# A patch embedding in plain float32 with 21 products of 128 rows instead of split float32 with 28 columns of 84 rows

### Which function is being tuned?

```python
patches = X.reshape(B, C, 8, 28, 8, 28)            # B = 64, C = 3
patches = patches.transpose(0, 2, 4, 1, 3, 5).reshape(B, 64, 3 * 28 * 28)
tokens = jnp.einsum('bpi,hi->bph', patches, W) + b # HID = 128
tokens = jnp.concatenate([cls, tokens], axis=1)
h = tokens * pos_embed[None, :, :]
...
h = h + attn(layernorm(h))
h = h + ffn(layernorm(h))
```

### Which lines change?

The pixels and the patch weights are no longer split: each column is multiplied once, with both operands in plain float32. A group's 28 columns are arranged as seven pieces of three "main" columns in partitions 0 to 83 plus one "extra" column, whose 84 rows are copied in three blocks of 28 into partitions 96 to 123 beside the three main columns; the weights are laid out alike. So a piece is three products of 128 rows. The ring has four places. VectorE copies all mains and the extras of pieces 2 and 5, ScalarE the other extras. The loads of groups 2 to 7 are written out one by one instead of in a hardware loop, and the experts' weights are split before the last group.

```diff
+PQ = 3
+NPC = PATCH // CK
+MAIN = PQ * NPC
+X0 = 3 * P // 4
+RING = 4
...
-        ring_hi = sb("ring_hi", [P, 2, CK * GT], F32R)
-        ring_lo = sb("ring_lo", [P, 2, CK * GT], F32R)
+        ring = sb("ring", [P, RING, PQ, GT])
+        w_patch = sb("w_patch", [P, NPC, PQ, HID])
...
+        def chunk_rows(q):
+            return min(P // 4, ROWS - q * (P // 4))
+        def by_vector_too(p):
+            return p in (2, 5)
+        def main_columns(u, p):
+            return x_chunk[0:ROWS, u, :, p * PQ:(p + 1) * PQ]
+        def ring_columns(n):
+            return ring[0:ROWS, n % RING].rearrange("p q t -> p t q")
+        def extra(eng_copy, g, p, ready):
+            n = g * NPC + p
+            for q in range(PQ):
+                a, r = q * (P // 4), chunk_rows(q)
+                ins = eng_copy(ring[X0:X0 + r, n % RING, q], x_chunk[a:a + r, g % 2, :, MAIN + p])
+            ins.then_inc(ready, 1)
...
-            with sp.Fori(1, NG // 2) as i:
-                for u in range(2):
-                    sp.wait_ge(low_parts_ready, (i * 2 + u - 1) * NCK)
-                    load_images(sp, i * 2 + u, u)
+            for g in range(2, NG):
+                sp.wait_ge(mains_ready, (g - 1) * NPC)
+                sp.wait_ge(extras_by_scalar, extras_before((g - 1) * NPC, False))
+                sp.wait_ge(extras_by_vector, extras_before((g - 1) * NPC, True))
+                load_images(sp, g, g % 2)
...
-                        act.activation(hi_chunk[0:ROWS, r], x_chunk[0:ROWS, u, :, k * CK:(k + 1) * CK], ACT.Copy
-                                       ).then_inc(high_parts_ready, 1)
...
+            for g in range(NG):
+                act.wait_ge(images_loaded[g % 2], (g // 2 + 1) * X_LOADED)
+                for p in range(NPC):
+                    n = g * NPC + p
+                    if by_vector_too(p):
+                        continue
+                    if n >= RING:
+                        act.wait_ge(pieces_used, n - RING + 1)
+                    extra(copy, g, p, extras_by_scalar)
+                if g == NG - 2:
+                    expert_weights_high_parts()
...
-                dve.tensor_tensor(lo_chunk[0:ROWS, r], x_chunk[0:ROWS, u, :, k * CK:(k + 1) * CK],
-                                  hi_chunk[0:ROWS, r].bitcast(F32), ALU.subtract).then_inc(low_parts_ready, 1)
...
+            for g in range(NG):
+                dve.wait_ge(images_loaded[g % 2], (g // 2 + 1) * X_LOADED)
+                for p in range(NPC):
+                    n = g * NPC + p
+                    if n >= RING:
+                        dve.wait_ge(pieces_used, n - RING + 1)
+                    dve.tensor_copy(ring_columns(n), main_columns(g % 2, p)).then_inc(mains_ready, 1)
+                    if by_vector_too(p):
+                        extra(dve.tensor_copy, g, p, extras_by_vector)
+                    if g and p == 2:
+                        tokens(g - 1, (g - 1) % 2)
+                if g == NG - 2:
+                    expert_weights_low_parts()
+            tokens(NG - 1, 1)
...
-                        for j in range(CK):
-                            for w in (w_hi, w_lo):
-                                a = (k * CK + j) * HID
-                                ins = pe.matmul(ps[:, u, :], w[:, a:a + HID], ring_hi[:, r, j * GT:(j + 1) * GT],
-                                                start=(k == 0 and j == 0 and w is w_hi), stop=False)
...
+            def group(g):
+                if g >= 2:
+                    pe.wait_ge(tokens_ready, g - 1)
+                for p in range(NPC):
+                    n = g * NPC + p
+                    pe.wait_ge(mains_ready, n + 1)
+                    if by_vector_too(p):
+                        pe.wait_ge(extras_by_vector, extras_before(n + 1, True))
+                    else:
+                        pe.wait_ge(extras_by_scalar, extras_before(n + 1, False))
+                    for q in range(PQ):
+                        ins = pe.matmul(ps[:, g % 2, :], w_patch[:, p, q], ring[:, n % RING, q],
+                                        start=(p == 0 and q == 0), stop=(p == NPC - 1 and q == PQ - 1))
+                    ins.then_inc(pieces_used, 1)
```

More of the change, by code:

```diff
@@ L113, in build @@
         arena = sb("arena", [P, 2 * XG + E * HID + HID])
-        ring_hi = sb("ring_hi", [P, 2, CK * GT], F32R)
-        ring_lo = sb("ring_lo", [P, 2, CK * GT], F32R)
-        w_hi = sb("w_hi", [P, PATCH * HID + 4 * HID], F32R)
-        w_lo = sb("w_lo", [P, PATCH * HID + 4 * HID], F32R)
+        ring = sb("ring", [P, RING, PQ, GT])
+        w_patch = sb("w_patch", [P, NPC, PQ, HID])
+        ring_hi = sb("ring_hi", [P, 2, GT + P], F32R)
+        ring_lo = sb("ring_lo", [P, 2, GT + P], F32R)
+        w_hi = sb("w_hi", [P, E * HID + E + 4 * HID], F32R)
+        w_lo = sb("w_lo", [P, E * HID + E + 4 * HID], F32R)
         h = sb("h", [P, NT * HID])
@@ L133, in build @@
         b_col, ct_col, p0_col, hc_col, eps_col = (cols[:, i:i + 1] for i in range(5))
-        WP0 = PATCH * HID
+        WP0 = E * HID + E
         x_raw = arena[:, 0:2 * XG].rearrange("p (s n) -> p s n", s=2)
@@ L194, in build @@
         patch_weights_turned = sem("patch_weights_turned")
-        patch_weights_high = sem("patch_weights_high")
-        patch_weights_low = sem("patch_weights_low")
+        patch_weights_by_scalar = sem("patch_weights_by_scalar")
+        patch_weights_by_vector = sem("patch_weights_by_vector")
         toeplitz_rows_stored = sem("toeplitz_rows_stored")
         toeplitz_copies_stored = sem("toeplitz_copies_stored")
[L199 to L202, removed]
+        mains_ready = sem("mains_ready")
+        extras_by_scalar = sem("extras_by_scalar")
+        extras_by_vector = sem("extras_by_vector")
+        pieces_used = sem("pieces_used")
         tokens_ready = sem("tokens_ready")
@@ L241, in build, with turned_columns @@
         CLS_BANK = PR_BANKS[3]
+        w_columns = w_patch[:].rearrange("p m q f -> p (m q) f")
+        def turned_columns(b):
+            return ps[:, b % WT_BANKS, :].rearrange("p (k f) -> p k f", f=HID)
         def load_images(eng, g, slot):
@@ L280, in build, with extras_before @@
         x_chunk = x_raw.rearrange("p s (t j) -> p s t j", j=PATCH)
-        hi_chunk = ring_hi[:].rearrange("p r (j t) -> p r t j", j=CK)
-        lo_chunk = ring_lo[:].rearrange("p r (j t) -> p r t j", j=CK)
+        def chunk_rows(q):
[12 more added lines that the diff above has]
+            ins.then_inc(ready, 1)
+        def extras_before(n, vector):
+            v = sum(by_vector_too(m % NPC) for m in range(n))
+            return v if vector else n - v
         h_b = h[:, 0:NG * GT].rearrange("p (n t) -> p n t", t=GT)
@@ L288, in build @@
         EW_BANKS = [2, 3, 4, 7]
+        SW0 = 2 * ST * TOK
         def by_vector(n, k):
@@ L301, in tokens_of @@
             return h_b[:, n - 1] if n else h_cls
-        LAST = NG * NCK
         bs = stat[:, 0:30].rearrange("p (k n) -> p k n", n=6)
@@ L1023, in _ @@
             sp.wait_ge(prepared_by_tensor, T_F0)
-            sp.wait_ge(patch_weights_low, NCK)
+            sp.wait_ge(patch_weights_by_scalar, 3)
+            sp.wait_ge(patch_weights_by_vector, 3 + 2 * PQ)
             sp.wait_ge(toeplitz_rows_stored, 16)
@@ L1055, in _ @@
         def _(pool):
[L1057 to L1060, removed]
+            pool.memset(w_patch[HV:P], 0.0).then_inc(rings_zeroed, 1)
+            for r in range(RING):
+                pool.memset(ring[HV:P, r], 0.0).then_inc(rings_zeroed, 1)
             def zero_slot(q, half):
@@ L1066, in zero_slot @@
                             ).then_inc(toeplitz_blocks_zeroed, 1)
-            pool.wait_ge(rings_zeroed, 6)
-            pool.wait_ge(low_parts_ready, (NG - 1) * NCK)
+            pool.wait_ge(rings_zeroed, 1 + RING)
+            pool.wait_ge(mains_ready, (NG - 1) * NPC)
+            pool.wait_ge(extras_by_scalar, extras_before((NG - 1) * NPC, False))
+            pool.wait_ge(extras_by_vector, extras_before((NG - 1) * NPC, True))
             for half in (1, 0):
@@ L1106, in _ @@
             act.activation(cols[:, 5:6], eps_col, ACT.Sqrt)
-            act.wait_ge(rings_zeroed, 6)
-            for b in range(NCK):
+            act.wait_ge(rings_zeroed, 1)
+            for b in (0, 2, 4):
                 act.wait_ge(patch_weights_turned, b + 1)
-                act.activation(w_hi[0:ROWS, b * GT:(b + 1) * GT], ps[0:ROWS, b % WT_BANKS, :], ACT.Copy
-                               ).then_inc(patch_weights_high, 1)
+                act.activation(w_columns[0:ROWS, b * CK:(b + 1) * CK], turned_columns(b)[0:ROWS], ACT.Copy
+                               ).then_inc(patch_weights_by_scalar, 1)
             act.wait_ge(prepared_by_vector, V_MID)
@@ L1145, in _ @@
[L1145 to L1152, removed]
@@ L1155, in _, with expert_weights_high_parts @@
-            act.wait_ge(high_parts_used, LAST)
-            act.wait_ge(low_parts_used, LAST)
+            def expert_weights_high_parts():
```

(73 more changed lines are left out.)

### What does the profiler show before the change?

One profiled execution on the slowest core, in us unless ns is written; L12 is line 12 of the kernel. 1 busy time (PEld: TensorE's weight loads), 2 busy tenths in 40 slices (PEclk: granted clock), 3 DMA queues, 4 the chain that ended last, 5 costly groups with the idle time before them and its releaser, 6 DMA issues.

```text
span 561.7 us, 6268 instructions
## 1 busy us (share of the span) xinstructions
PE 412.9 (74%) x1925; PEld 308.9 (55%) x1925; DVE 456.7 (81%) x656; ACT 356.1 (63%) x411; POOL 138.5 (25%) x181
## 2 busy tenths in 40 slices
PE   2457776777687778687766655988549889999994
PEld 1335453555465556555443333988537566677653
DVE  5459996999799998999888784325699989999996
ACT  2289996999799979999398887002224634443431
POOL 8000000000000000050204320002663446676565
PEclk9869998999989998999888775999959989999999
DMA  7969465727574666637300000477000000000001
GB/s 246 230 178 240 111 195 156 200 77 195 147 198 127 173 170 177 192 158 142 49 1 1 1 0 1 76 121 105 4 0 1 2 19 20 15 5 20 20 19 40
DMA packets 78096, 53.76 MB, mean 96 GB/s; under 512 B 29254, under 2 KB 77078, under 8 KB 77846
## 3 DMA queue, kind: packets, MB, share of 16 engines
q1 hardware_dynamic: 77126, 52.92, 37.2%
q10 hardware_dynamic: 944, 0.53, 0.3%
HBM read 51.11 MB, written 5.47 MB: 101 GB/s over the span
## 4 chain that ended last, share of the span: by engine, by line
DVE 35%; ACT 18%; SPq 17%; PE 14%; issue 9%; DMA 5%; POOL 1%; DVEq 0%; POOLq 0%; ACTq 0%
SPq L247 15%; DVE ring_lo L1266 12%; ACT ring_hi L1141 8%; DVE arena L788 8%; PE ps L1551 5%; ACT arena L1187 5%; DMA arena<-in_x_dram 3%; ACT ring_hi L1130 3%; PE ps L954 2%; DVE arena L1352 2%; SPq L270 2%; DMA arena<-toeplitz_copies 2%; PE ps L956 1%; PE ps L955 1%; PE ps L1459 1%
## 5 line engine op out<-in xcount | busy, mean ns | idle before, releaser
L1266 DVE TENSOR_TENSOR ring_lo<-arena,ring_hi 84x2048 fp32r<-84x2048 f32 x56 | 214.2, 3861 | 30.3 <-ACT ring_hi L1141 16.3
L1141 ACT ACTIVATE ring_hi<-arena 84x2048 fp32r<-84x2048 f32 x42 | 161.0, 3897 | 19.0 <-DMA arena<-in_x_dram 11.7
L1459 PE MATMUL ps<-ring_lo,w_hi 128*128 128x512 f32 x224 | 68.1, 426 | 52.3 <-DVE ring_lo L1266 52.3
L1453 PE MATMUL ps<-ring_hi,w_hi 128*128 128x512 f32 x224 | 91.6, 409 | 18.5 <-ACT ring_hi L1130 12.4
L1453 PE MATMUL ps<-ring_hi,w_lo 128*128 128x512 f32 x224 | 90.7, 405 | 0.0
L1459 PEld LDWEIGHTS ps<-ring_lo,w_hi 128*128 128x128 f32 x224 | 38.3, 190 | 81.2 <-DVE ring_lo L1266 76.1
L788 DVE COPY_PREDICATED arena<-arena,ps 128x512 f32<-128x512 int32 x99 | 72.2, 734 | 7.5 <-ACT arena L618 0.7
L954 PE MATMUL ps<-w_hi,ring_hi 128*128 128x512 f32 x132 | 59.5, 451 | 7.5 <-DVE arena L788 7.5
L1065 POOL MEMSET arena<- 64x1024 f32 x8 | 7.3, 950 | 229.9 <-DVE ring_lo L1266 229.9
L1453 PEld LDWEIGHTS ps<-ring_hi,w_hi 128*128 128x128 f32 x224 | 44.2, 197 | 30.7 <-ACT ring_hi L1130 13.4
L1130 ACT ACTIVATE ring_hi<-arena 84x2048 fp32r<-84x2048 f32 x14 | 54.2, 3917 | 10.8 <-DMA arena<-in_x_dram 9.2
(11 more groups left out here) (172 smaller groups left out, 590.7 us busy)
## 6 DMA issues: line engine op xcount, KB each, us to landing
arena<-in_x_dram SPq DMA_DIRECT2D x192, 196.0 KB
arena<-toeplitz_copies SPq DMA_DIRECT2D x48, 128.0 KB, 3.9
toeplitz_copies<-toeplitz_rows SPq DMA_DIRECT2D x1, 3072.0 KB
out_dram<-h SPq DMA_DIRECT2D x14, 128.0 KB, 2.4
arena<-in_L_tok_W_dram SPq DMA_DIRECT2D x1, 1176.0 KB, 6.4
con<-in_constants_dram SPq DMA_DIRECT2D x1, 297.5 KB, 3.2
arena<-in_L_attn_W_proj_dram ACTq DMA_DIRECT2D x1, 256.0 KB, 6.6
arena<-in_L_attn_W_filt_dram ACTq DMA_DIRECT2D x1, 192.0 KB, 6.9
```

The source lines that it names most:

```text
L1141: act.activation(hi_chunk[0:ROWS, r], x_chunk[0:ROWS, u, :, k * CK:(k + 1) * CK], ACT.Copy).then_inc(high_parts_ready, 1)
L1266: dve.tensor_tensor(lo_chunk[0:ROWS, r], x_chunk[0:ROWS, u, :, k * CK:(k + 1) * CK], hi_chunk[0:ROWS, r].bitcast(F32), ALU.subtract).then_ ...
L1453: ins = pe.matmul(ps[:, u, :], w[:, a:a + HID], ring_hi[:, r, j * GT:(j + 1) * GT], start=(k == 0 and j == 0 and w is w_hi), stop=False)
L1459: ins = pe.matmul(ps[:, u, :], w_hi[:, a:a + HID], ring_lo[:, r, j * GT:(j + 1) * GT], start=False, stop=(k == NCK - 1 and j == CK - 1))
```

### How long did it take before?

| | |
|---|---|
| median of three runs | 564.19 us (563.43 to 566.38) |
| the profiled execution | 563.67 us, span 561.7 us |
| TensorE | 412.9 us busy, 74% |
| VectorE | 456.7 us busy, 81% |
| ScalarE | 356.1 us busy, 63% |
| GpSimd | 138.5 us busy, 25% |
| DMA | 53.76 MB, mean 96 GB/s |

### Did it help?

Faster: a run takes 10.1% less time than it did.

The changed kernel takes 506.77 us (505.11 to 510.89, four runs) against 563.81 us (562.24 to 566.38, four runs) before: ratio 0.8995, 95% interval 0.8931 to 0.906. That is 57 us less. The prediction was 523 us with a range of 506 to 544.

The account below looks back on a forecast made before the run. VectorE's copies were taken to bound the patch stage at 26 us a group, loads just under; 36 us from eight groups plus about 4 us from expert weights gave 564 - 40 = 524 us, predicted as 523 us, range 506 to 544.

Parts of the forecast that it names:

- Step 1: Patch stage before the change: VectorE sets the pace at about 31 us a group (30.5 in the sum), image loads close behind.
- the sum: Whole kernel: 8 x (30.5 - 26) = 36 us from the groups plus about 4 us from expert weights; 564 - 40 = 524 us.
- Step 2: TensorE in the patch stage: 21 full float32 products take some 19 to 22 us per group, against 19 us before.
- Step 3: VectorE's main copies, 84x1536 per piece: priced like the scattered write, 1536 x 1.88 = 2.9 us each.
- Step 4: Contiguous 512-wide extras: 0.65 to 1 us each; ScalarE falls to 15 short copies, about 12 us, off the path.
- Step 5: Image loads, now unrolled: 22 to 25 us a group with landing, just under the 26 us of copies.
- Step 6: End of patch stage: about 4 us more saved, since the expert weights' low parts no longer trail the last group.
- Step 7: Stages after the patch stage: they keep their time.
- The other side: VectorE's 3-wide copy costs per short run, still 3.86 us; group 33 us, kernel 575 us; chance of slower 0.04.

### Why was the prediction right, and where it was off?

**The main cause.** In the patch stage the pixels of a group lie in one of two slots, and a slot's turn (reading it out, issuing its next 24 loads, waiting until they land) lasts two groups. Reading out fell from 32.0 to 17.8 us, because the split of VectorE and ScalarE was replaced by shorter copies; issuing fell from 24.5 to 20.4 us, because the loads left the hardware loop; landing grew from 2.8 to 5.2 us. So a group went from 29.4 to 21.3 us. Neither part alone does it. The kernel before with its loads written out, its split kept, took 556.26 us, 7 us less than before. The changed kernel with its loads in a register-addressed hardware loop, 1.22 us an issue, took 556.75 us. Together: 506.77 us. That loop is slower than the one of the kernel before, whose issues stood 1.02 to 1.05 us apart, so how much of the 57 us the old loop would have kept was not measured. By its pace a group would be about 24.5 us, and the kernel some 19 us slower over six groups, an estimate.

**Step 1, "VectorE sets the pace before at 30.5 us a group, the loads close behind": held in the main.** VectorE's seven subtractions of 3.86 us and the tokens were 27.8 us of a group; waits made it 29.4 us, 1.1 less than the sum took. Writing out the loads alone brought only 7 us.

**Step 2, "the product stream of TensorE stays about as long, 19 to 22 us a group": held.** The 21 float32 products were busy 155.9 us over eight groups, 19.5 us each; with the loads lightened by a colour they ran without a gap at 18.0 us a group.

**Step 3, "a main copy takes 2.9 us, as a scattered write costs 1.9 ns an element": this term was mis-sized.** It took 1.635 us, 1.06 ns an element. The rate of 1.9 ns came from an operation with two sources and was carried to one with a single source. With the mains written as a maximum of the source with itself, nothing else changed, each took 2.905 us and the kernel 526.08 us: the predicted copy and, within 3 us, the predicted kernel. The Trainium skill, page "VectorE: DVE Perf Modes", section "Why `tensor_tensor` can't do 2×_2P or 4×", says that fetching two elements of one tensor at a time takes both read ports, and that a two-source operation needs the second port for its other tensor. The traces agree in direction, with 1.78 times. How much of either duration comes from the pattern (three of every 28 elements read, and written to three places 2 KB apart) is open: no run changed the pattern alone.

**Step 4, "an extra of 512 elements takes 0.65 to 1 us, ScalarE about 12 us a group, off the path": half right.** It took 661 ns on VectorE, but 1174 ns on ScalarE, so 17.6 us a group, and ScalarE was not off the path. Its extras are the last to read a slot, SyncE waited for them in three of six groups (4.2 us in all), and they are 21.7% of the chain from 60 to 205 us. ScalarE converts 128x512 contiguous elements in 620 ns in the same kernel; the extras read every 28th element. The Trainium skill, page "SBUF — State Buffer", section "Door 1: The DMA port swizzle", notes that an access that crosses to a new 16-byte line pays a penalty; the two durations agree with that, but no run isolated it.

**Step 5, "written-out loads take 22 to 25 us with landing and just fit under 26 us of copies": the loads held, the comparison did not.** Issues and landing took 24.1 to 25.6 us, but VectorE's group is 7 x 1.635 + 6 x 0.66 + 0.75 = 16.2 us. The 20.4 us of issues are above that, and above TensorE's 18.0. So the pace passed from VectorE to SyncE's queue, and to the slot's turn, which adds the reading out to the load. Two runs show the queue's part from both sides: 16 issues instead of 24 took the kernel to 483.28 us, and half the bytes in the same 24 issues only to 498.0, with the issue still 810 ns.

**Step 6, "4 us more, as the experts' weights no longer trail the last group": not seen as such.** Before, the last subtraction ended at 269.8 and the last tokens were stored at 272.1 us, so only 2.3 us were to be had. After, VectorE's last copy ends at 206.8, and it waits 5.45 us for TensorE before the store at 212.3.

**Step 7, "the later stages keep their time": nearly.** They gave back 3.7 us of the 59.8, 3.0 of it in the Toeplitz products, at a granted clock of 0.92 instead of 0.97. Why the clock is lower there is open.

**The other side, "a copy costs by the short run, 3.86 us, 575 us": did not happen.** A copy took 1.635 us for 512 runs of three. (By the sum's own terms this side gives 580 us and not 575: eight groups of 33 instead of 30.5 us, less the 4 us.)

**The sum.** It had 8 x (30.5 - 26) = 36 us from the groups and 4 us from the experts' weights, 40 us in all; measured were 57. A group in the middle of the stage gained 8.1 us and not 4.5, as it took 21.3 us after and not 26: the copies' price is the error that counts. Starting from 30.5 instead of 29.4 us put about 9 us into the sum that were not there, and so brought the forecast nearer to the result by luck. The direction and the large gain were foreseen, but VectorE as the limit of the changed kernel was not what happened. The measured 506.77 us lies 0.8 us above the lower end of the range of 506 to 544, and one of the four runs (505.11) lies below it.

### What carries over to other kernels?

Before taking a rate from one instruction to another, ask how many tensors it reads: here float32 with two sources was 1.78 times as long as with one, on the same elements. When an engine's work is cut, list the next limits with their price in the same stage and take the highest (here VectorE 16.2, ScalarE 17.6, TensorE 18.0 and 24 issues 20.4 us a group), and count DMA issues as one of them: a price per issue, however few bytes each moves. With two slots, add up one slot's turn as well, reading out plus issuing plus landing, and halve it (here 21.8 us): it can be longer than each of its parts. And try a loop of loads written out: alone it may bring little, and still be what lets another change pay.

### What did the runs show of the hardware?

- A DMA issue on SyncE's queue took 810 ns for 196 KB and for half of it, and the next followed 0.85 us after its start; 24 of them cost 20.4 us, whatever was moved. With register addresses in a hardware loop it took 868 ns and a spacing of 1.22 us.
- The last load of a group landed 3.7 to 5.2 us after its issue with 196 KB in each, and 1.7 to 1.9 us after it with half.
- A float32 copy of 84x1536 within SBUF, three of every 28 elements read and written to three places 2 KB apart, took 1.635 us with one source and 2.905 us with two.
- 512 elements, every 28th one read, took VectorE 661 ns and ScalarE 1174 ns; partitions (32 or 20) made no difference (1178 and 1165 ns on ScalarE).
